# Splitting the queries of the last two head groups by q mod 64 instead of by q, in a fused attention and routed feed-forward layer

### What is the reference?

```python
# x: (8, 1024, 256); 16 heads of 16
q, k, v = split(einsum('bsd,ndh->bnsh', x, W_qkv))
attn = softmax(q @ k.T * 0.25 + causal_mask)
out  = (attn @ v)                       # (b, n, q, h)
out  = out.reshape(B, 256, 1024)        # row d = 16 n + q // 64, column s = 16 (q % 64) + h
x    = layernorm(x + einsum('bds,nhd->bsd', out, W_out))
# feed-forward: three-tap mix along s, 9 paths 256->64->256, the path picked by argmax of a small tanh router
xm   = m0 * x[s-1] + m1 * x[s] + m2 * x[s+1]
h    = xm @ W1[p] + b1 ;  y_p = h @ W2[p] + b2 ;  idx = argmax(tanh(xm @ Wo1 + bo1) @ Wo2 + bo2)
x    = layernorm(x + layernorm(x + y_idx) * gamma + beta)
```

### Which lines change?

Quads 2 and 3 go through two halves of the queries, q mod 64 below 32 and the rest, with 8 steps of keys each, where the step of key tile kt covers the 512 - 64 kt queries of the half that can see it. For this the queries of these quads lie in sequence order in their own part of `qs`, the product reads 32 of every 64, the four (or two) narrow exponentials of a step share one bank and one instruction, and every step has a mask, of 64 columns a head. Both halves need the maxima of the whole quad. When the first half of quad 3 is done, tiles 0 to 3 are sent, normalised, transposed and mixed; VectorE does the copies and the first tap of these, which ScalarE did. The buffers of the two parts are laid over each other so that both may be in use; the transposes use one half of `ps_m`, so the last half quad has three score banks.

```diff
+def step_width(j, c, kt):
+    if j >= HALVED:
+        return CHUNK - kt * 2 * HW
+    return CHUNK - max(kt * P - c * CHUNK, 0)
+STEPS = [(j, c, kt) for j, c in BLOCKS for kt in (HALF_STEPS if j >= HALVED else CHUNK_STEPS[c])]
...
-        while i < len(ROWS) and (i < FIRST_ROWS + n if n <= QUAD * CT else spent / per_quad <= done + LEAD) \
+        while i < len(ROWS) and (i < FIRST_ROWS + n if n <= QUAD * CT else spent / per_quad <= RISE * done + LEAD) \
...
+TURNED_BEFORE = {NSTEPS - 2: 0, NSTEPS - 1: 1}
...
+            for s, (j, c, kt) in enumerate(STEPS):
...
+                elif j >= HALVED:
+                    pool.wait_ge(exps, ENTRIES_TO[s])
+                    tile = probs[:, s % PB, :, 0:2 * HW].rearrange("p n (i j) -> p n i j", i=2)
+                    pool.affine_select(out=tile, in_=tile, compare_op=ALU.is_ge, fill=0.0, base=c * HW,
+                                       pattern=[[0, QUAD], [2 * HW, 2], [1, HW]], channel_multiplier=-1).then_inc(masked, 1)
+                if j and st in (8, 10, 11):
+                    add_quad(j - 1, (8, 10, 11).index(st))
+                if (j, st) == (QUADS - 1, 5):
+                    early(pool, "prepare")
+                if (j, st) == (QUADS - 1, 11):
+                    send_last(0)
+                if (j, st) == (QUADS - 1, 13):
+                    early(pool, "norms")
+            send_last(1)
...
-                if n % NSC == QUAD * CT:
+                if n == (first_entry(j, 1) if j < HALVED else first_entry(j)):
                     pe.wait_ge(maxima_sent[j][1], 16)
...
+                        queries = q_late[0:MROWS, late_head(j, h), :].rearrange("r (i h j) -> r h i j", h=2, j=HW)
+                        made = pe.matmul(to.rearrange("p (i j) -> p i j", j=HW), keys, queries[:, c, 2 * kt:2 * TILES, :],
+                                         start=True, stop=True)
...
+            while s < NSTEPS:
+                if s in TURNED_BEFORE:
+                    early(pe, TURNED_BEFORE[s])
                 values(s)
                 s += 1
...
+        def early_vector(dve):
+            dve.wait_ge(added, QUADS - 1)
+            begin_stats(0)
             last_weights(0)
+            add_last(0)
             first_norm(0)
             first_norm(1)
             normalize(0)
             normalize(1)
+            keep_transposed(0)
+            start_mix(0)
             mix(0)
+            keep_transposed(1)
+            start_mix(1)
             mix(1)
+            begin_stats(1)
+
+        def vector(dve):
             choose(0)
             mask_hidden(0)
             choose(1)
+            last_weights(1)
+            add_last(1)
+            first_norm(2)
+            first_norm(3)
+            mask_hidden(1)
+            mix(2)
+            second_norm(0)
             mix(3)
             mix(4)
...
+        def tensor(pe):
+            pe.wait_ge(ffn_loaded, 16)
+            for c in range(2):
+                for i in range(2):
+                    hidden(c, i)
+                if c == 0:
+                    pe.wait_ge(exps, NENT)
+                route(c)
+                for i in range(2, MC):
+                    if c and i - 2 < len(mask_banks(0)):
+                        masks(0, i - 2)
+                    hidden(c, i)
+            pe.wait_ge(o_kept, CHUNKS * QUADS)
+            output(0, range(FCH[0][1]))
+            masks(1, 0)
+            masks(1, 1)
             transposes(2)
+            masks(1, 2)
+            output(1, (0,))
+            transposes(3)
+            output(1, (1,))
+            for c in range(2, FCHUNKS):
```

More of the change, by code:

```diff
@@ L49, with first_entry, first_step, last_step @@
 WARM = 9
-STEPS = [(0, 0), (0, 3), (0, 1), (0, 2), (1, 1), (1, 0), (1, 5), (1, 4), (1, 7), (1, 3), (1, 6), (1, 2)]
-NST = len(STEPS)
-NSC = QUAD * NST
+CHUNK_STEPS = [[0, 3, 1, 2], [1, 0, 5, 4, 7, 3, 6, 2]]
+HALF_STEPS = [0, 7, 1, 6, 2, 5, 3, 4]
+BLOCKS = [(j, c) for j in range(QUADS) for c in range(CHUNKS)]
+def step_width(j, c, kt):
[3 more added lines that the diff above has]
+STEPS = [(j, c, kt) for j, c in BLOCKS for kt in (HALF_STEPS if j >= HALVED else CHUNK_STEPS[c])]
+NSTEPS = len(STEPS)
+ENTRIES = []
+for _s, (_j, _c, _kt) in enumerate(STEPS):
+    _m = min(QUAD, CHUNK // step_width(_j, _c, _kt)) if _j >= HALVED else 1
+    _m = 2 if _m == 3 else _m
+    ENTRIES += [(_s, tuple(range(h, h + _m))) for h in range(0, QUAD, _m)]
+NENT = len(ENTRIES)
+ENTRIES_TO = [sum(e[0] <= s for e in ENTRIES) for s in range(NSTEPS)]
+def first_entry(j, c=0):
+    return min(n for n, (s, _) in enumerate(ENTRIES) if STEPS[s][:2] == (j, c))
+def first_step(j, c):
+    return min(s for s, st in enumerate(STEPS) if st[:2] == (j, c))
+def last_step(j, c):
+    return max(s for s, st in enumerate(STEPS) if st[:2] == (j, c))
+def is_masked(s):
+    j, c, kt = STEPS[s]
+    return j >= HALVED or kt >= c * CT
 PB = 5
@@ L173, with score_banks, last_user @@
 WIDE = BANKS + 4
-PV_AT = [end + (PV_LAG if end < WIDE_FROM + WIDE else WIDE_LAG) for end in range(QUAD, QUADS * NSC + 1, QUAD)]
+NARROW_FROM = first_entry(QUADS - 1, CHUNKS - 1)
+def score_banks():
+    banks = []
+    for n in range(NENT):
+        if n < WIDE_FROM:
+            banks.append(n % BANKS)
+        elif n < NARROW_FROM:
+            banks.append((n - WIDE_FROM) % WIDE)
+        else:
+            banks.append((n - NARROW_FROM) % BANKS)
+    return banks
+SCORE_BANKS = score_banks()
+def last_user(n):
+    return max((m for m in range(n) if SCORE_BANKS[m] == SCORE_BANKS[n]), default=-1)
+PV_AT = [end + (PV_LAG if end < WIDE_FROM + WIDE or last_step(QUADS - 1, 0) - 2 < s <= last_step(QUADS - 1, 0) else WIDE_LAG)
+         for s, end in enumerate(ENTRIES_TO)]
+TURNED_BEFORE = {NSTEPS - 2: 0, NSTEPS - 1: 1}
+assert all(a < b for a, b in zip(PV_AT, PV_AT[1:]))
 def taken_by_vector(k):
@@ L482, in sync, with gpsimd @@
                     spread_inverse(j - 1)
-            for c in range(CHUNKS):
-                sp.wait_ge(o_kept, CHUNKS * (QUADS - 1) + c + 1)
+            for half in range(2):
+                sp.wait_ge(o_kept, CHUNKS * (QUADS - 1) + half + 1)
                 for h in range(QUAD):
[L487 to L493, removed]
+                    send_last_sums(sp, half, h)
+        def gpsimd(pool, early):
             pool.memset(causal[:, 0:SEQ - P], 0.0).then_inc(zeros_made, 1)
@@ L538, in add_quad, with send_last @@
                     pool.tensor_tensor(rows, rows, heads, ALU.add).then_inc(added, 1)
+            def send_last(half):
+                pool.wait_ge(o_kept, CHUNKS * (QUADS - 1) + half + 1)
+                for h in range(QUAD):
+                    send_last_values(pool, half, h)
             split_late(EARLY)
[L541 to L552, removed]
@@ L607, in scalar @@
             act.activation(wsum[:, :], ps_o[:, 0:D], ACT.Copy).then_inc(wsum_kept, 1)
[L608 to L614, removed]
+            keep_at = {PV_AT[last_step(j, c)]: (j, c) for j, c in BLOCKS[:-2]}
+            for n, (s, heads) in enumerate(ENTRIES):
+                width = step_width(*STEPS[s])
                 for k in ROWS_BEFORE[n]:
@@ L717, in vector, with tensor @@
                     row(i)
-            for n in range(QUADS * NSC):
+            for n in range(NENT):
                 for k in ROWS_BEFORE[n]:
                     row(k)
-                j, left = divmod(n, NSC)
-                if 1 <= j < QUADS and left == 5 * QUAD:
-                    invert(j - 1)
+                for j in range(1, QUADS):
+                    if n == first_entry(j) + 5 * QUAD:
+                        invert(j - 1)
             keep_o(QUADS - 1, 0)
-        def tensor(pe):
+        def tensor(pe, early):
             def proj_free(u):
@@ L791, in row @@
                     pe.wait_ge(max_split, CHUNKS * j + c + 1)
+                    if j >= HALVED:
+                        for t in range(CT):
+                            turned = pe.transpose(unit[0:PARTS * QUAD, 0, t * P // 2:(t + 1) * P // 2].bitcast(BF16),
+                                                  mparts[:, :, t:QUAD * CT:CT].rearrange("p i n -> p (i n)"), ident16[:, :])
+                        turned.then_inc(max_turned, 1)
+                        return
                     pe.transpose(unit[0:PARTS * QUAD * CT, 0, 0:P // 2].bitcast(BF16),
@@ L801, in product @@
                 def product(out, h, kc, wide, start, stop):
-                    return pe.matmul(out, qs[0:TROWS, c, j * QUAD + h, q], ks[0:TROWS, kc, j * QUAD + h, 0:wide],
+                    if j < HALVED:
+                        queries = q_early[0:TROWS, c, j * QUAD + h, q]
+                    else:
+                        queries = q_late[0:TROWS, late_head(j, h), qt * P:(qt + 1) * P]
+                    return pe.matmul(out, queries, ks[0:TROWS, kc, j * QUAD + h, 0:wide],
                                      start=start, stop=stop)
@@ L821, in values @@
             def values(s):
-                j, st = divmod(s, NST)
-                c, kt = STEPS[st]
```

(73 more changed lines are left out.)

324 lines of the change are left out of this document (157 added, 167 removed).

### What does the profiler show before the change?

How to read it: one execution, slowest core, us unless ns; L and a number is a source line. 1 busy time by engine, 2 the same in 40 slices (tenths; PEclk the granted TensorE clock), 3 DMA queues, 4 the chain that set the end, 5 groups by cost and what they waited for, 6 DMA issues and landing times.

```text
span 234.7 us, 3572 instructions; the slowest of 8 cores (231.8 to 234.7 us)
## 1 busy us (share of the span) xinstructions
PE 195.6 (83%) x1163; PEld 98.6 (42%) x1166; DVE 162.5 (69%) x459; ACT 125.3 (53%) x280; POOL 75.4 (32%) x119
## 2 busy tenths in 40 slices
PE   7667998887898999999999998994079899998930
PEld 6214753332332433334333332220058777776720
DVE  3045889787877869788697880173884577677984
ACT  1141421635677777786777888994077662414211
POOL 1041560516534122145221453158345211102142
PEclk9897999999999999999999999998556999999995
DMA  5843392402723923100031001320100000001011
GB/s 89 210 110 99 87 264 80 118 16 68 203 73 98 313 114 48 52 4 0 5 50 51 0 3 30 59 58 15 31 0 1 3 0 0 22 3 46 0 67 45
DMA packets 14604, 14.88 MB, mean 63 GB/s; under 512 B 4903, under 2 KB 12423, under 8 KB 14327
## 3 DMA queue, kind: packets, MB, share of 16 engines
q1 hardware_dynamic: 13217, 12.74, 20.5%
q0 software_dynamic: 736, 1.41, 2.5%
q10 hardware_dynamic: 633, 0.50, 1.1%
HBM read 5.80 MB, written 1.15 MB: 30 GB/s over the span
## 4 chain that ended last, share of the span: by engine, by line
PE 51%; DVE 22%; ACT 10%; DMA 5%; issue 4%; SPq 3%; POOL 3%; ACTq 0%; POOLq 0%; DVEq 0%
PE ps_o L835 13%; DVE shown L657 12%; PE ps_m L802 8%; PE ps_s L856 8%; PE ps_h L1378 7%; ACT probs L623 5%; PE ps_y L1418 4%; DMA x_t<-x_t_d 3%; PE ps_o L751 3%; SPq L353 2%; PE ps_t L1418 2%; PE ps_k L1403 1%; PE ps_c L1387 1%; PE ps_m L856 1%; DVE hm L1258 1%
## 5 line engine op out<-in xcount | busy, mean ns | idle before, releaser
L657 DVE CUSTOM_DVE_ANT_0 shown<-ps_m,causal 128x640 bf16<-128x640 f32 (+3 forms) x96 | 80.8, 886 | 18.7 <-PE ps_m L802 18.3
L623 ACT ACTIVATE probs<-ps_s 128x512 f32<-128x512 f32 (+3 forms) x171 | 77.1, 511 | 28.7 <-PE ps_s L856 27.4
L802 PE MATMUL ps_m<-ks,qs 96*128 96x512 bf16 (+3 forms) x192 | 46.3, 328 | 7.8 <-DVE mx L657 5.1
L856 PE MATMUL ps_s<-qs,ks 99*128 99x512 bf16 (+3 forms) x171 | 47.3, 331 | 0.9 <-ACT probs L623 0.7
L549 POOL TENSOR_SCALAR_AFFINE_SELECT probs<-probs 128x512 f32<-128x512 f32 x32 | 20.3, 635 | 75.6 <-ACT probs L623 75.5
L835 PE MATMUL ps_o<-probs,vq 128*32 128x512 f32 (+3 forms) x384 | 40.7, 497 | 2.7 <-ACT probs L623 1.2
L856 PEld LDWEIGHTS ps_s<-qs,ks 99*128 99x128 bf16 x171 | 15.1, 97 | 40.3 <-ACT probs L623 28.7
L802 PEld LDWEIGHTS ps_m<-ks,qs 96*128 96x128 bf16 x192 | 16.5, 98 | 25.6 <-DVE mx L657 14.2
L1378 PE MATMUL ps_h<-xm,ffn_weights 128*128 128x256 f32 (+1 forms) x100 | 23.9, 382 | 0.9 <-DVE xm L1218 0.9
L1378 PEld LDWEIGHTS ps_h<-xm,ffn_weights 128*128 128x128 f32 x100 | 17.9, 219 | 3.4 <-DVE xm L1218 1.3
L1123 ACT ACTIVATE hid<-ps_h,ffn_weights 128x256 f32<-128x256 f32 (+1 forms) x20 | 8.6, 430 | 14.2 <-PE ps_h L1378 14.1
(11 more groups left out here) (115 smaller groups left out, 249.1 us busy)
## 6 DMA issues: line engine op xcount, KB each, us to landing
ffn_weights<-ffn_d SPq DMA_DIRECT2D x1, 1555.0 KB, 11.5
qs<-parts SPq DMA_DIRECT2D x12, 128.0 KB, 2.4
ks<-parts SPq DMA_DIRECT2D x12, 128.0 KB, 2.4
x_t<-x_t_d SPq DMA_DIRECT2D x4, 256.0 KB, 8.0
x_rows<-x_rows_d SPq DMA_DIRECT2D x1, 1024.0 KB, 7.3
qs<-parts SPq DMA_DIRECT2D x14, 64.0 KB, 2.7
ks<-parts SPq DMA_DIRECT2D x14, 64.0 KB, 2.0
heads_in<-o_sb SPq DMA_DIRECT2D x12, 64.0 KB, 2.5
```

The costliest lines, as they stand in the source:

```text
L623: act.activation(probs[:, (NST * j + st) % PB, h, 0:width], score_bank(n)[:, 0:width], ACT.Exp, scale=SCALE)\
L657: taken = dve.tensor_tensor_reduce(out=shown[:, k % 2, i * CHUNK:i * CHUNK + width], in0=unit[:, i * CHUNK:i * CHUNK + width], in1=causal[ ...
L802: return pe.matmul(out, qs[0:TROWS, c, j * QUAD + h, q], ks[0:TROWS, kc, j * QUAD + h, 0:wide], start=start, stop=stop)
L856: pe.matmul(score_bank(n)[:, 0:width], ks[0:MROWS, kt // CT, j * QUAD + h, kt % CT * P:(kt % CT + 1) * P], qs[0:MROWS, c, j * QUAD + h, of ...
```

### How fast was the old version?

| | |
|---|---|
| time, median of 3 | 238.7 us (237.64 to 238.86) |
| profiled execution: time, span | 236.47 us, 234.7 us |
| PE, DVE, ACT, POOL busy | 195.6, 162.5, 125.3, 75.4 us |
| granted PE clock, mean of the core shown | 0.935 |
| exponentials (ScalarE) | 171 instructions, 77.1 us on `ps_s`; 21 more, 9.0 us, on `ps_m` |
| masks (GpSimd) | 32 of 635 ns |
| value matmuls | 384 instructions, 40.7 us |

### What did the forecast say?

Only latency was taken to bound the stretch from the last value to the first hidden matmul, ScalarE the 21 us before it. Sum: 238.7 - 15 + 3 + 2 + 2 = 230.7 us, range 225 to 236.5.

### Faster or slower?

The edit cost 5.6% of the run time.

The changed kernel takes 252.0 us in the median of four executions, against 238.17 us for the kernel before on the same chip: a ratio of 1.0561, with a 95% interval of 1.0467 to 1.0654. It is slower. One of the four, of 263.23 us, was disturbed and is left out of the ratio; the other three lie between 250.48 and 253.23 us.

The account below looks back on a forecast made before the run.

Parts of the forecast that it names:

- the overlap: Tiles 0 to 3's chain beside the last block of scores: at most 15 us to be had, 3 and 2 us taken off.
- The attention itself gets a little longer: Quads 2 and 3: 64 more small matmuls, more masks, three score banks last, ScalarE saving about 1 us; net loss 2 us.
- the strongest way to be slower: TensorE stalls 6 us each for early transposes and quads 2 and 3's maxima, clock falls: 242 us; slower had chance 0.09.
- nearly all of quad 3: The 21 us before the gap, bound by ScalarE (18.75 of 21.0 busy), so one block lasts some 10.5 us.
- starts about 3 us into the last block: Tiles 0 to 3's chain starts there because values lag the scores, and still needs some 12 us.
- where I said 3: The first hidden matmul should come about 3 us behind the last value, so 3 us of the gain are returned.
- the 12 us of gap: From the last value matmul (161.5 us) to the first hidden matmul (173.7 us): 12.2 us, TensorE doing little more than transposes.
- VectorE has both jobs, so I take 2 us off: Tiles 4 to 7's 12 us chain runs beside three tiles' hidden and output work, about 18 us of TensorE; 2 us lost.
- The 2.8 us of hidden matmuls at a granted clock of 0.50: Hidden matmuls up to 179.2 us (5.5 us) take about 2.8 us more than at full clock; part of the 15 us.

### Why was the prediction wrong?

The kernel became slower by 13.4 us, for two reasons: the attention part lost about 10 us, and the overlap, which was to bring 10 us, lost another 3 to 5 us. Three measured steps show it. Moving the rows of scores whose maxima VectorE takes early, done alone in the old kernel, gave a ratio of 1.0213 (5.1 us). Taking quads 2 and 3 in halves as well, with the old order of the feed-forward part, gave 1.0417 (9.9 us). Starting the feed-forward chain of tiles 0 to 3 early on top gave 1.0561 (13.4 us). In the median spans of the cores in the profiled executions the steps are 233.1, 239.8, 244.2 and 249.1 us, the last two 11.1 and 16.0 us above the first. Of the 21 us by which 230.7 us missed, about 8 belong to the attention part (2 us said, 9.9 measured) and about 13 to the overlap (10 us to be gained, 3.4 lost).

- "The attention itself gets a little longer", by 2 us net: this term was sized five times too small, and it is the main cause of the slower kernel. I compared columns, instructions and masks, which indeed differ little. But a half of q mod 64 holds queries from the whole sequence, so it needs the maxima of the whole quad before its first score. So VectorE's work, which ran beside the scores nearly to the end, has to be done before quad 3 begins (that was said, as the strongest way to be slower, but priced as a stall and not as lost overlap). From the end of the rows to the last exponential it was 30.5 us instead of 18.1, with ScalarE at the pace and VectorE idle (3.04 us busy); with the rows early alone it was 27.4. That one edit to the old kernel costs 5.1 us of time. Putting the rows later again (their pace raised by a factor of 1.10 instead of 1.17) gave 253.93 us, since quad 2 then stalls for 2.1 us and the granted clock falls. I had read the stretch of 21 us as "nearly all of quad 3" and concluded that nothing changes there; with the factor of 1.17, 23,552 columns of exponentials stand behind the last row, where before it was 16,128.
- The other 3.1 us of that stretch, and 1.7 us before it (rows ending at 139.9 us against 138.2 us in the old kernel with early rows), go with the halves: 16 steps for 12, a mask for each, three score banks in the last half. By the ratios it is 4.9 us of time. These were not taken apart, so their cause stays open. Leaving out the addition of quad 2 shortens the stretch from the rows to the last exponential by 0.4 us.
- The early chain "starts about 3 us into the last block": wrong. It needed the addition of quad 2 too, whose sums go through DRAM and whose additions share GpSimd's queue with the masks; VectorE waited 7.2 us for it. Without that addition, and with the sends on another queue, the first hidden matmul came 5.1 us earlier and the kernel took 248.07 us. Because the two last value steps had been put behind the early transposes, the first hidden matmul did follow the last value at once (-0.1 us, where I said 3), which looks like success in the trace and is none: counted from the last exponential, it came after 9.3 us instead of 13.4. So of the 12 us of gap only 4 were won. Letting the values go first moved the last value by 8.7 us to the front, and the kernel took 255.13 us, longer than with them behind.
- "VectorE has both jobs, so I take 2 us off": the direction was right, the size wrong. From the first hidden matmul to the end it was 69.4 us instead of 61.0, 8.4 us more, though the first three tiles were mixed already. With the old order the 61.1 us were back. VectorE is 94% busy from 171.7 to 180.7 us (8.48 of 9.00) and does the copies and first taps that ScalarE did, while ScalarE has nothing to do. In its order tiles 4 to 7 come behind the first hidden results, so it began their sums 10.1 us behind the last value where it was 2.8 us, though they had landed at about 186 us and it began at 190.68. The end follows this point: in the four kernels that have the early chain and this order of the feed-forward part, from there to the end it is 58.4 to 59.2 us, whether it comes at 184.7, 189.9, 191.0 or 192.1 us. So the earlier last value bought nothing. That VectorE's order is the cause is read from these traces; a run with tiles 4 to 7 moved forward in it was not made. Meanwhile TensorE idles a second time, and the output matmuls run at a low granted clock: 4.61 us for what takes 2.16. Moving these matmuls behind the hidden ones took about 3 us off this stretch, but only 1.1 us off the time.
- The 2.8 us of hidden matmuls at a granted clock of 0.50 were to be saved. They were saved there, and lost again: the changed kernel has two stretches of low granted clock, 0.62 over 9.0 us and 0.67 over 20.7 us, each with a hole in TensorE's work ahead of or in it.

### What carries over to other kernels?

Before work is reordered so that some results are complete early, ask what each piece needs and not only how much work it is: here an earlier half of the outputs wanted all of the maxima, and took away the work that another engine did beside it. This chain was cut in two to fill an idle gap, but both parts went through VectorE, the first waited for a slow input, and the second stood in VectorE's order behind work that depends on the first. So price the second chain, follow the first back to its last input, and look up where each engine's order puts the second. And measure a gap from the last work that is the bottleneck's own (here the last exponential), not from an instruction that the change itself moves.

### What did the runs show of the hardware?

Where the early work was put behind the masks and values, VectorE's instructions on 128x128 tiles took on average 627 ns instead of 326 ns while GpSimd added beta to 128x256 tiles beside them (six instructions, 1.8 us; on all eight cores the four beside additions alone took 703 to 730 ns, and the one behind the additions 337 to 341 ns). In the changed kernel, too, one VectorE comparison on 128x9 elements took 1.05 us beside such additions (184.62 us), where 0.18 us is usual. The Trainium skill, "SBUF — State Buffer", section "SBUF: two separate sides", says that VectorE and GpSimd share one pair of ports as an exclusive lock held for the whole instruction, for VectorE instructions in a two-port mode or with two SBUF inputs (these only against a GpSimd instruction that reads SBUF, as an addition does); the times agree with that, since each of the four took about as long as an addition (677 ns) or a little longer. Four of the six have two SBUF inputs; the other two multiply one SBUF tile by a scalar, and no run shows their mode. That the lock is the cause was not tested by itself.

That a mask can stand behind unrelated work of its engine is seen in the waits of TensorE for GpSimd's masks (2.5 us in two waits). The Trainium skill, "PSUM — Partial Sum Buffer", section "Engine vs sequencer instructions", states that GpSimd's queue is strictly first in, first out; the trace agrees: the last two masks start at 176.56 us, behind the early norm, though their exponentials had ended by 171.53 us.
